# Output projection and B u of a fused adaLN block as three fp32r products on split operands

## What was changed

The operands of both products are split into a high part, rounded to fp32r by a ScalarE copy, and a low part, the difference to it. `gate * y` and `u` are split in every slot: ScalarE copies (`high_y`, `high_u`), VectorE subtracts (`low_y`, `low_u`). W_out and B are split once (ScalarE copy, GpSimd subtraction). Each product then is high x high, high x low and low x high in fp32r. Blocks 0 and 1 keep the plain output projection (`unsplit`), and blocks 0 and 1 keep the input term of the start-up. In the step schedule y and the gate go one step earlier, the output projection and what follows it (projection, second norm, logits, routing) two steps later, B u from step 49 to step 55 with the split of u at step 53. GpSimd's residual waits for the split of u, whose low part lies in memory that the residual and the norms use. The buffer of B u is placed in memory of `ht`, and the semaphores are merged.

```diff
@@ -169,6 +173,12 @@
         g_tmp = carve([2, C], at=6 * X2_COLS + 2 * C)
         own_group = carve([NB, S], at=6 * X2_COLS + 4 * C)
         assert 2 * N <= taken[0]
+        gy_lo = memory_kv[:, gy_end - FI * BT:gy_end].rearrange("p (f n) -> p f n", n=BT)
+        u_hi = memory_kv[:, 4 * X2_COLS - BT:5 * X2_COLS].rearrange("p (f n) -> p f n", n=BT)
+        u_lo = memory_kv[:, 2 * X2_COLS:2 * X2_COLS + FI * BT].rearrange("p (f n) -> p f n", n=BT)
+        b_hi = memory_end[:, FI * (TAPS - 1):FI * (TAPS - 1) + (FI - 1) * S + P]
+        assert taken[0] <= memory.shape[1] - memory_end.shape[1] + FI * (TAPS - 1)
+        gy_hi = [gy_hi01[:, 0], gy_hi01[:, 1], gy_hi2]
 
 
         memory_r = sb("memory_r", [P, 4 * INNER * KC + 4 * KC * BT], F32R)
@@ -378,20 +396,31 @@
 
 
         SCAN_AT = {2 + 2 * k: k for k in range(SCAN)}
-        PE_TRANSPOSE_N2, PE_Y, PE_OUT, PE_PROJECT, PE_TRANSPOSE_H2, PE_LOGITS, PE_BU = 20, 24, 27, 31, 40, 44, 49
-        DVE_PIECES = {
+        PE_TRANSPOSE_N2, PE_Y, PE_OUT, PE_PROJECT, PE_TRANSPOSE_H2, PE_LOGITS, PE_BU = 19, 23, 29, 33, 42, 46, 55
+        DVE_EARLY = {
             0: ("carry", 0), 2: ("norm", 0), 6: ("norm", 1), 9: ("norm", 2), 12: ("norm", 3), 15: ("norm", 4),
-            24: ("gate", 0), 29: ("x2", 0), 31: ("x2", 1), 33: ("x2", 2), 34: ("x2", 3), 37: ("x2", 4),
-            35: ("conv", 0), 39: ("conv", 1),
+            23: ("gate", 0), 26: ("gate", 1),
         }
+        DVE_LATER = {
+            31: ("x2", 0), 33: ("x2", 1), 35: ("x2", 2), 36: ("x2", 3), 39: ("x2", 4),
+            37: ("conv", 0), 41: ("conv", 1), 53: ("u", 0),
+        }
 
         def tiles(i, p, t=0, n=1):
 
             return bass.ds(i * (2 * TT) + p * TT + t, n)
 
+        def unsplit(i, p):
+
+            return i == 0
+
         def late(i, p):
 
             return 4 if is_first(i, p) else 0
+
+        def later(i, p):
+
+            return 2 if is_first(i, p) else 0
 
         def strip_copy(copy, k):
 
@@ -689,8 +718,14 @@
                     row_norms(*c)
                     if ahead >= 2:
                         conv_out(*a)
+                        pool.wait_ge(parts_ready, upto(*a, 3, -3))
                         residual(*a)
                     tile(2)
+                    if first:
+                        pool.wait_ge(act_const, WOUT_HI)
+                        pool.wait_ge(out_mm, TT + 1)
+                        nc.gpsimd.tensor_tensor(wout_lo[:], wout[:], wout_hi[:].bitcast(F32), ALU.subtract
+                                                ).then_inc(pool_const, 1)
                     tile(3)
 
                 first_norms(0, 1)
@@ -730,7 +768,7 @@
 
                 def slot(i, p, ahead):
                     if ahead:
-                        pieces(ahead, following(i, p), (i + 1, p), lambda t: low_v(i, p, t))
+                        pieces(ahead, following(i, p), (i + 1, p), lambda t: low_v(i, p, t), is_first(i, p))
                     else:
                         for t in range(TT):
                             for n in range(*OP_GROUPS[t]):
@@ -804,10 +843,22 @@
                 def bu_store(i, p):
                     act.wait_ge(bu_mm, upto(i, p, 1, 1))
                     wait(act, bu_out, past(i, p, 16, 0, -32))
-                    nc.scalar.copy(bu[:], ps[0:S, X1, :]).then_inc(bu_ready, 1)
+                    nc.scalar.copy(bu, ps[0:S, X1, :]).then_inc(bu_ready, 1)
                     act.wait_ge(bu_ready, past(i, p, 1, 1, -2))
                     act.dma_start(bu_dram[bass.ds(i * 2 + p, 1)].rearrange("a (g s) t -> s (a g) t", s=S),
-                                  bu[:].rearrange("s (g t) -> s g t", g=NB)).then_inc(bu_out, 16)
+                                  bu.rearrange("s (g t) -> s g t", g=NB)).then_inc(bu_out, 16)
+
+                def high_y(i, p):
+
+                    act.wait_ge(u_ready, upto(i, p, 1, 1) + CONV_MORE)
+                    act.wait_ge(parts_ready, upto(i, p, 3, -2))
+                    nc.scalar.copy(gy_hi01, gy[:, 0:2])
+                    nc.scalar.copy(gy_hi2, gy[:, 2]).then_inc(hi_ready, 1)
+
+                def high_u(i, p):
+
+                    act.wait_ge(u_ready, upto(i, p, 1, 1) + CONV_MORE)
+                    nc.scalar.copy(u_hi, sg).then_inc(hi_ready, 1)
 
                 def row_squares(i, p):
 
@@ -953,11 +1005,14 @@
                     x_parts(*c)
                     if ahead >= 2:
                         conv_sigmoid(*a)
+                        high_u(*a)
                     exp(*c)
+                    high(2)
                     if ahead >= 2:
                         bu_store(*a)
-                    high(2)
                     store(2)
+                    if first:
+                        nc.scalar.copy(wout_hi[:], wout[:]).then_inc(act_const, 1)
                     high(3)
                     store(3)
 
@@ -986,6 +1041,8 @@
                 first_sigmoid(2, 1)
                 evacuate_projection(FI + 1, 2 * FI, 0, 1)
                 exp(0, 0)
+                act.wait_ge(pool_const, B_LO - 1)
+                nc.scalar.copy(b_hi, bmt[:]).then_inc(act_const, 1)
 
                 def slot(i, p, ahead):
                     if ahead:
@@ -1124,7 +1181,19 @@
                     dve.wait_ge(y_mm, upto(i, p, 1, 1) + FI - 1)
                     dve.wait_ge(proj_evac, upto(i, p, 2 * FI, 2 * FI))
                     y = gy.rearrange("p f (n g) -> p f n g", g=NB)
-                    tt(y, y, ps[:, X0:X0 + FI, :].rearrange("p f (g n) -> p f n g", g=NB), ALU.mult).then_inc(gy_ready, 1)
+                    tt(y, y, ps[:, X0:X0 + FI, :].rearrange("p f (g n) -> p f n g", g=NB), ALU.mult).then_inc(parts_ready, 1)
+
+                def low_y(i, p):
+
+                    dve.wait_ge(parts_ready, upto(i, p, 3, -2))
+                    dve.wait_ge(hi_ready, upto(i, p, 2, 0))
+                    tt(gy_lo[:, 0:2], gy[:, 0:2], gy_hi01.bitcast(F32), ALU.subtract)
+                    tt(gy_lo[:, 2], gy[:, 2], gy_hi2.bitcast(F32), ALU.subtract).then_inc(parts_ready, 1)
+
+                def low_u(i, p):
+
+                    dve.wait_ge(hi_ready, upto(i, p, 2, -1))
+                    tt(u_lo, sg, u_hi.bitcast(F32), ALU.subtract).then_inc(parts_ready, 1)
 
                 def op(ins):
                     more.done(ins)
@@ -1497,14 +1569,19 @@
                                 scan_step(SCAN_AT[r], *c)
                                 if SCAN_AT[r] == SCAN - 1:
                                     state_parts(*c)
-                            if r in DVE_PIECES:
-                                kind, n = DVE_PIECES[r]
-                                if not (is_first(i, p) and kind == "norm"):
+                            if is_first(i, p) and r == FIRST_GATE:
+                                gate_times_y(*c)
+                            if r in DVE_EARLY:
+                                kind, n = DVE_EARLY[r]
+                                if not (is_first(i, p) and kind in ("norm", "gate")):
                                     piece(n, kind, c, a, ahead)
+                            if r_later in DVE_LATER:
+                                kind, n = DVE_LATER[r_later]
+                                piece(n, kind, c, a, ahead)
                             if is_first(i, p) and r in LATE_NORMS:
                                 norm_piece(LATE_NORMS[r], *a)
-                            if r >= DVE_ROUTE and r - DVE_ROUTE < ROUTE_PIECES:
-                                route_piece(r - DVE_ROUTE, *c)
+                            if r_later >= DVE_ROUTE and r_later - DVE_ROUTE < ROUTE_PIECES:
+                                route_piece(r_later - DVE_ROUTE, *c)
                         elif s in MAX_STEPS:
                             max_piece(MAX_STEPS[s])
                     if ahead == 0:
@@ -1603,12 +1680,15 @@
 
                 def input_term(i, p):
 
-                    pe.wait_ge(u_ready, upto(i, p, 1, 1) + CONV_MORE)
+                    pe.wait_ge(parts_ready, upto(i, p, 3, -3))
+                    pe.wait_ge(pool_const, B_LO)
                     pe.wait_ge(proj_evac, upto(i, p, 2 * FI, 2 * FI))
                     pe.wait_ge(h2t_ready, upto(i, p, 1, 0))
                     for f in range(FI):
-                        ins = nc.tensor.matmul(ps[:, X1, :], bmt[:, f * S:f * S + P], sg[:, f, :],
-                                               start=(f == 0), stop=(f == FI - 1))
+                        cols = slice(f * S, f * S + P)
+                        for n, (b_part, u_part) in enumerate(((b_hi, u_hi), (b_lo, u_hi), (b_hi, u_lo))):
+                            ins = nc.tensor.matmul(ps[:, X1, :], b_part[:, cols], u_part[:, f],
+                                                   start=(f == 0 and n == 0), stop=(f == FI - 1 and n == 2))
                     ins.then_inc(bu_mm, 1)
 
                 def carry_piece(i, p):
@@ -1642,7 +1722,7 @@
 
                     if is_first(i, p):
                         pe.wait_ge(s_parts_ready, 1)
```

(93 more changed lines are left out.)

## The computation

```python
h = layernorm(x) * ln_w + ln_b
data, gate = split(h @ W_in)
u = silu(causal_conv(data, conv_w))          # three taps
Bu = einsum('bti,si->tbs', u, Bm)            # "B u": 384 -> 16
states = scan(state @ M + Bu)
y = einsum('tbs,is->bti', states, Cm)
out = (sigmoid(gate) * y) @ W_out            # "output projection": 384 -> 256
x = x + ga * (h + out)
# then, on layernorm(x): logits = xn @ sn - sigmoid(gates), routing weights w,
q, k, v = (einsum('ne,neh->nh', w, einsum('nc,ech->neh', x, p)) for p in (q_proj, k_proj, v_proj))
# softmax attention, output experts, x + gb * (...)
```

## Where the time went without the edit

| | before |
|---|---|
| time, median of 3 (range) | 1401.12 us (1399.64 to 1401.91) |
| profiled execution, its time and its span | 1401.72 us, span 1399.8 us |
| mean granted TensorE clock, share of full speed | 0.997 |
| TensorE products, busy | 1364.2 us, 97% |
| VectorE busy | 1153.2 us, 82% |
| ScalarE busy | 686.1 us, 49% |
| GpSimd busy | 724.8 us, 52% |
| output projection (L1667), 192 records, busy | 42.8 us |
| B u (L1610), 36 records, busy | 16.9 us |

### Its profile

The page is one execution under the profiler, slowest core; times in us unless marked ns, Lnnn a source line. Parts: engine busy times, 40 slices in busy tenths (PEclk is TensorE's granted clock), DMA queues, the critical chain, the costliest instruction groups (busy, mean ns, idle before and its releaser), DMA issues. The chain is left out here.

```text
span 1399.8 us, 21106 instructions
## 1 busy us (share of the span) xinstructions
PE 1364.2 (97%) x6982; PEld 1207.1 (86%) x6982; DVE 1153.2 (82%) x2178; ACT 686.1 (49%) x1350; POOL 724.8 (52%) x640
## 2 busy tenths in 40 slices
PE   7989999999999999999999899999999999999998
PEld 5888999999999999999999777878787878788776
DVE  6886885868868778685778798989898999999877
ACT  4711314013022040220101498888878888888984
POOL 1551411314013141140123387988888888989897
PEclk9999999999999999999999999999999999999999
DMA  8201110110101101101147500010000010000000
GB/s 227 84 16 32 40 28 27 41 32 24 34 31 36 28 27 41 31 26 28 50 136 244 196 12 16 16 31 16 31 16 31 9 35 12 15 31 16 9 15 31
DMA packets 83390, 63.01 MB, mean 45 GB/s; under 512 B 14241, under 2 KB 76113, under 8 KB 83025
## 3 DMA queue, kind: packets, MB, share of 16 engines
q1 hardware_dynamic: 55136, 46.00, 10.5%
q10 hardware_dynamic: 28144, 15.67, 3.8%
HBM read 36.55 MB, written 25.03 MB: 44 GB/s over the span
## 5 line engine op out<-in xcount | busy, mean ns | idle before, releaser
L1793 PE MATMUL ps<-w_hi,memory_r 128*128 128x384 f32 x2048 | 561.3, 341 | 2.3 <-POOL w_lo L728 1.8
L1481 DVE SCALAR_TENSOR_TENSOR wst<-ps,w_cur,wst 128x384 f32<-128x384 f32 x480 | 295.2, 615 | 150.7 <-PE ps L1793 134.1
L2016 POOL TENSOR_TENSOR memory_rest<-memory_rest,pf 128x512 f32<-128x512 f32 x247 | 345.6, 1399 | 66.9 <-ACT pf L2123 58.4
L1793 PEld LDWEIGHTS ps<-w_hi,memory_r 128*128 128x128 f32 x2048 | 373.6, 188 | 6.9 <-issue 4.1
L1793 PE MATMUL ps<-w_lo,memory_r 128*128 128x384 f32 x1024 | 343.3, 335 | 0.0
L2189 DVE TENSOR_TENSOR p_lo<-pf,p_hi 128x512 fp32r<-128x512 f32 x256 | 282.5, 1104 | 35.0 <-ACT p_hi L2125 34.0
L1793 PEld LDWEIGHTS ps<-w_lo,memory_r 128*128 128x128 f32 x1024 | 192.6, 188 | 4.7 <-issue 1.4
L2123 ACT ACTIVATE pf<-ps 128x512 f32<-128x512 f32 x256 | 153.2, 598 | 71.8 <-PE ps L2304 60.0
L2083 ACT COPY ps<-shift_rows 128x512 f32<-128x512 f32 x254 | 151.6, 597 | 5.8
L2125 ACT ACTIVATE p_hi<-ps 128x512 fp32r<-128x512 f32 x256 | 152.1, 594 | 0.0
L2170 DVE TENSOR_REDUCE mx<-ps 128x1 f32<-128x512 f32 x224 | 147.6, 679 | 1.2 <-PE ps L2293 1.2
(11 more groups left out here) (261 smaller groups left out, 2203.6 us busy)
## 6 DMA issues: line engine op xcount, KB each, us to landing
qk_scratch<-wst ACTq DMA_DIRECT2D x56, 128.0 KB, 2.2
x_scratch<-memory SPq DMA_DIRECT2D x8, 512.0 KB, 2.9
o_scratch<-memory_rest SPq DMA_DIRECT2D x16, 256.0 KB, 3.4
x2b<-x_scratch SPq DMA_DIRECT2D x32, 128.0 KB, 2.5
out_x<-memory_rest SPq DMA_DIRECT2D x32, 128.0 KB, 1.7
v_scratch<-wst ACTq DMA_DIRECT2D x60, 64.0 KB, 1.8
memory<-in_x SPq DMA_DIRECT2D x7, 512.0 KB, 4.1
memory_r<-qk_scratch SPq DMA_DIRECT2D x9, 256.0 KB, 4.8
```

The lines of the kernel that those rows point to most:

```text
L1481: nc.vector.scalar_tensor_tensor(out=dst, in0=src, scalar=w, in1=dst, op0=ALU.mult, op1=ALU.add).then_inc(moe_acc, 1)
L1793: ins = nc.tensor.matmul(ps[:, s % MOE_BANKS, 0:H3], x_part[p][:, k, rows], w_part[:, k, e].rearrange("p t h -> p (t h)"), start=(k == 0 a ...
L2016: nc.gpsimd.tensor_tensor(p_sum[:, p], p_sum[:, p], pf[:, j % PB], ALU.add).then_inc(p_summed, 1)
```

## Expected

TensorE was taken to set the pace in the expert loop, its products following without a gap. From 1401 us, 9 saved on products and 10 added for the late split of u gave 1402 us, range 1391 to 1409.

## Timing with the edit

The kernel now needs 0.69% more time.

| | before | after |
|---|---|---|
| time, median of 4 (range) | 1400.38 us (1399.08 to 1401.91) | 1410.59 us (1408.79 to 1411.28) |
| ratio, 95% interval | | 1.0069 (1.0057 to 1.0081) |
| span of the profiled execution | 1399.8 us | 1408.4 us |
| TensorE products, busy | 1364.2 us | 1360.4 us |
| VectorE busy | 1153.2 us | 1176.1 us |

The change makes the kernel 10 us, 0.7%, slower. TensorE has less to do, and the kernel takes longer all the same.

A forecast was written before the change was run, and what follows sets the result against it.

The forecast's parts named there:

- The saving: TensorE's output projection 5.2 to 4.3 us, B u 2.7 to 2.1 us: 1.5 us a block, 9 us in all.
- The split of gate times y: ScalarE and VectorE before the output projection: its two subtractions, 1.9 us, end half a step before step 29, so it fits.
- The split of u: VectorE's 1.75 us subtraction from step 53, ending 1.5 to 2 us after TensorE is ready: 9 to 12 us over six blocks.
- The sum: Whole kernel: 1401 - 9 + 10, so 1402 us.
- That the residual waits for the split of u: GpSimd's residual beside VectorE: its waiting takes GpSimd off VectorE's neck meanwhile; no size given.
- holds later routing pieces: VectorE's routing after the split of u: the delayed residual on GpSimd holds it; no size in the sum.
- the way to a slower end: After step 53 the residual holds routing until the four accumulator banks run out: another 1 us a block, 1408 us.
- The start-up: Start of the kernel: adds under 1 us.
- 9 against 10: Six blocks: 9 us saved on TensorE's products against 10 us for the late split of u, giving 1402 us.

## Afterwards

### Why the prediction was wrong, and where it was right

The main cause: GpSimd's large elementwise operations hold VectorE's operations on SBUF until they end, and the change took away the slack that covered this. Before, three routing operations were held too (2.29, 1.82 and 1.67 us), but the 2.8 us of the fp32 B u, in which TensorE fills no accumulator bank, began where the first hold ended, and VectorE caught up. Now a shorter B u comes six steps later and needs VectorE's subtraction first, and the residual's two holds lie beside it and behind it. TensorE, which sets the pace and had no waits there before, now waits 11.0 us ahead of B u and 3.6 us for accumulator banks behind it in six slots, more than the 9 us that the shorter products give back. With the split of u two steps earlier and GpSimd's residual cut to 4 columns, and everything that the change adds on VectorE still there, the kernel took 1391.9 us; with the residual whole it took 1414.1. With GpSimd's u product cut to 24 elements the changed kernel took 1401.6 us instead of 1410.6.

- The saving was said to be 1.5 us a block, 9 us in all. Right: the output projection went from 5.2 to 4.30 us and B u from 2.8 to 2.19, and the kernel with the earlier split and the small residual is 9.4 us faster than before the change.
- The split of gate times y was said to fit. Right, as far as the waits go: in all six blocks TensorE went into the output projection without one. Changing the output projection alone (B u in plain fp32, two steps behind its old place) gave 1398.9 us for 1401.1, less than its 5 us, and within its interval no change at all; of the five slots behind the first, three are 1.0 us shorter, one 0.4 shorter and one 0.1 longer, and the first is 0.8 longer.
- The split of u was said to be late by 1.5 to 2 us, 9 to 12 us over six blocks, because the first routing operation is held until the u product on GpSimd ends and B u no longer leaves VectorE time to catch up. Right: 1.64 to 2.26 us, 11.0 together, with the operation held for 1.88 us and the subtraction begun 3.1 us after its operand was there. The sum took it at 10.
- That the residual waits for the split of u was said to keep GpSimd off VectorE until then. Right: with this wait taken out the kernel took 1432.4 us.
- The step that failed is the term that the sum left out. That the delayed residual "holds later routing pieces" was said, given no price in 1401 - 9 + 10, and only named as the way to a slower end, another 1 us a block. It belonged in the sum: the residual, released by the split, holds two more routing operations for 2.40 and 1.55 us, and TensorE waits for a bank behind B u, 0.45 us in each of six slots, 2.7 us in all. With the split two steps earlier the residual comes sooner and costs more: the wait ahead of B u was gone, 0.9 and 1.6 us of bank waits came, and the kernel took 1414.1 us.
- The start-up was said to add under 1 us, and the sum has nothing for it. Up to the first slot nothing is added (its first scan product starts at 83.6 us for 83.8). The cost lies in that slot: GpSimd's one subtraction for the low part of W_out, 1.84 us, holds a routing operation for 1.41 us, and TensorE waits 0.84 us for a bank.
- Two rests had no term at all. 1.6 us up to attention is unexplained. Attention, with the same code, takes 615.4 us for 614.0 in the profiled executions. There the difference lies in its last 200 us, where the granted clock was 0.50 for 3 us in the changed kernel alone, with products at 0.43 us instead of 0.23. Whether the change brings that about was not tried.
- 9 against 10 came out as a draw in the sum, 1402 us. With the waits as measured, 1401 - 9 + 11.0 + 2.7 + 0.8, it gives 1406.5, still inside the range, whose upper end was 1409. What carries the time out to 1410.6 are the two rests, and 1.6 us by which the medians lie further apart (10.2 us) than the two profiled spans (8.6 us), less the 0.6 us by which the sum starts above the 1400.4 us measured before. The mechanism named for the slower end, at 1408, was the one to put in the likeliest case.

The Trainium skill, in SBUF — State Buffer, section "Who interferes with whom", says that a VectorE instruction with two SBUF inputs contends with a GpSimd instruction that reads SBUF, that the contention is an exclusive lock, and that issue order decides who blocks. The traces agree: 0.22 to 0.23 us alone, up to 2.40 us behind GpSimd, ends together within 0.1 us, and no stretch for the accumulations that read PSUM (0.61 us while the residual ran). By the same section ScalarE never waits on anyone. The traces agree here too: its copy of u took 1.48 us with GpSimd idle, and 1.48 us beside the residual's first operation in the kernel without the residual's wait.

### What to carry to other kernels

Where VectorE and GpSimd share a stretch, price each small VectorE operation on SBUF at the rest of the GpSimd operation that it will meet, and look at where both are after the change, not before. A gap on the pacing engine that looks like waste (the 2.8 us of fp32 B u at step 49) can be what lets another engine catch up; moving it away takes that slack too. And when a wait is moved to one side, follow the engine on: twice here the wait only went from the product to the accumulator banks (with B u two steps later 1411.9 us, with the split of u two steps earlier 1414.1 us, for 1410.6).

### What was unexpected of the hardware

Waits in a row on TensorE cost more than their length. With the residual's wait taken out, waits of 1.2 to 1.6 us stood behind each other around 450 us, the granted clock was 0.71 over the 6 us from 450 to 456 and 0.50 from 453 to 459, and the products of B u behind them followed at 0.43 us instead of 0.23, which is the 1.2 GHz level. That kernel took 1432.4 us where the waits alone had been expected to make 1420 to 1425. With B u two steps later, waits of 0.6 to 0.8 and 1.4 us stood within 3 us of each other, and the clock fell to 0.50 behind them in three of six slots, which took 92.8 to 93.0 us where two others took 91.3 and 91.7. In the changed kernel, with one wait of 1.6 us and one of 0.3 in a slot, B u's products kept 0.23 us.
